# A vision tower with state-space mixing and experts: the kernel coefficient on another engine, and a new order of weight loads and last experts

**Profiler page.** One profiled execution on the slowest core, in us unless ns is written; L12 is line 12 of the kernel. 1 busy time (PEld: TensorE's weight loads), 2 busy tenths in 40 slices (PEclk: granted clock), 3 DMA queues, 4 the chain that ended last, 5 costly groups with the idle time before them and its releaser, 6 DMA issues.

```text
span 286.5 us, 7358 instructions
## 1 busy us (share of the span) xinstructions
PE 240.0 (84%) x3077; PEld 191.9 (67%) x3077; DVE 143.7 (50%) x354; ACT 98.3 (34%) x239; POOL 143.1 (50%) x155
## 2 busy tenths in 40 slices
PE   0499944398868999798999999999999999999830
PEld 0499944243434445786888898799888888888730
DVE  1599979979872888574444335322122121122210
ACT  2788931751367334000232322322133232133210
POOL 4222680547971444427318765465554665552461
PEclk9999995558999999799999999999999999999995
DMA  7999675000111000023428766676666886656411
GB/s 220 323 332 357 240 285 211 5 5 0 49 48 39 0 0 0 2 60 101 116 84 279 262 202 213 183 273 234 191 207 220 271 271 222 212 171 228 96 19 16
DMA packets 17548, 44.72 MB, mean 156 GB/s; under 512 B 3018, under 2 KB 11332, under 8 KB 15476
## 3 DMA queue, kind: packets, MB, share of 16 engines
q1 hardware_dynamic: 12468, 40.08, 40.2%
q0 software_dynamic: 4352, 3.64, 7.4%
q10 hardware_dynamic: 704, 0.67, 0.9%
HBM read 40.67 MB, written 3.71 MB: 155 GB/s over the span
## 4 chain that ended last, share of the span: by engine, by line
PE 64%; DVE 13%; POOL 9%; issue 5%; DMA 3%; ACT 2%; POOLq 1%; SPq 0%; DVEq 0%
PE bank L1207 11%; PE fw L1187 10%; PE fw L1195 9%; PE fw L1189 8%; PE bank L1176 5%; DMA Wr<-in_W 3%; PE bank L1216 3%; PE fw L1083 2%; PE fw L1081 2%; PE fw L1082 2%; DVE RB L767 2%; PE bank L1133 2%; PE bank L966 1%; PE bank L1093 1%; POOL rs L398 1%
## 5 line engine op out<-in xcount | busy, mean ns | idle before, releaser
L506 POOL DMA_INDIRECT out<-co,idn x32 | 48.3, 1510 | 54.1 <-DVE co L929 33.3
L921 DVE TENSOR_TENSOR conv<-conv,fw 128x444 f32<-128x444 f32 x32 | 19.8, 617 | 60.1 <-ACT conv L645 58.1
L497 POOL DMA_INDIRECT co<-x3d,idm x32 | 37.4, 1168 | 23.2 <-DVE scs L904 9.2
L1187 PE MATMUL fw<-conv,ring 128*128 128x148 f32 x192 | 41.3, 297 | 3.0 <-issue 1.9
L1189 PE MATMUL fw<-conv,ring 128*128 128x148 f32 x192 | 39.9, 289 | 0.0
L645 ACT ACTIVATE conv<-fw 128x444 f32<-128x444 f32 x32 | 17.3, 540 | 61.6 <-PE fw L1197 61.6
L1207 PE MATMUL bank<-ring,conv 128*32 128x192 f32 x768 | 34.6, 328 | 1.3 <-DVE co L929 1.3
L1187 PEld LDWEIGHTS fw<-conv,ring 128*128 128x128 f32 x192 | 30.1, 190 | 4.8 <-issue 2.9
L398 POOL TENSOR_TENSOR rs<-ve,half 112x4 f32<-112x4 f32 (+3 forms) x14 | 15.2, 1087 | 31.5 <-DVE ve L719 17.1
L1189 PEld LDWEIGHTS fw<-conv,ring 128*128 128x128 f32 x192 | 30.3, 190 | 0.0
L1207 PEld LDWEIGHTS bank<-ring,conv 128*32 128x32 f32 x768 | 23.8, 110 | 6.9 <-DVE co L929 1.5
(11 more groups left out here) (188 smaller groups left out, 435.3 us busy)
## 6 DMA issues: line engine op xcount, KB each, us to landing
ring<-in_Wexp SPq DMA_DIRECT2D x16, 1152.0 KB
ring<-in_Wexp SPq DMA_DIRECT2D x16, 576.0 KB, 3.9
RA<-in_xT SPq DMA_DIRECT2D x2, 1344.0 KB, 15.5
ring<-in_xtok SPq DMA_DIRECT2D x2, 672.0 KB, 8.6
ring<-in_xtok SPq DMA_DIRECT2D x1, 1344.0 KB, 17.3
RA<-in_xT SPq DMA_DIRECT2D x1, 1008.0 KB, 18.6
wsh<-in_Wsh SPq DMA_DIRECT2D x1, 864.0 KB, 15.0
x3d<-u SPq DMA_DIRECT2D x5, 168.0 KB, 2.1
```

Of the source, the lines that this page charges most:

```text
L497: g_.indirect_dma_start(out=xg[0:n, e % 2, hf, :], out_offset=None, in_=x3d, in_offset=row_list(idm[0:n, e, hf:hf + 1])).then_inc(gath[e % ...
L506: g_.indirect_dma_start(out=out_rows, out_offset=row_list(idn[0:n, e, hf:hf + 1]), in_=ob[0:n, e % 2, hf, :], in_offset=None, compute_op=A ...
L921: v.tensor_tensor(hT[:, k, 3 * hf:3 * hf + 3, :].rearrange("p f c -> p (f c)"), sg[:, hf, :], bank[2 * hf + 1][:, 0:3 * CAP], ALU.mult).th ...
L1187: t_.matmul(G[:, c], w[:, WG + a:WG + a + P], xgT[:, k, 0, :], start=(f % 3 == 0), stop=False, skip_group_check=True)
```

**Timings so far.**

| what | value |
|---|---|
| median of 3 runs | 289.43 us (288.62 to 290.38) |
| profiled execution: time, span | 288.27 us, 286.5 us |
| TensorE busy | 240.0 us (84%) |
| VectorE busy | 143.7 us (50%) |
| GpSimd busy | 143.1 us (50%) |
| ScalarE busy | 98.3 us (34%) |
| chain that ended last, by engine | TensorE 64%, VectorE 13%, GpSimd 9% |
| third block of patches (1344 KB): issue, time to landing | 4.09 us, 17.3 us |
| last rows product of expert 15: start, length | 272.62 us, 2.16 us |

**Task.**

```python
# tokens: 32 images, 36 patches of 768 values each, width 192, and a class token: 37 rows an image
h = layernorm(patches(x)) @ W + b
h = concat(cls, layernorm(h)) + pos
# state-space layer: 192 channels, 64 poles each
A = A_re + 1j * A_im
A_bar = exp(delta * A)
coef = C_mat * (A_bar - 1.0) / A * B_mat
K = einsum('dn,dnl->dl', coef, exp(delta * A * l))      # l = 0..36
h = h + causal_convolution(layernorm(h), K)             # by FFT
# experts: 16, each takes its 148 best tokens of 1184
x = layernorm(h)
scores = sigmoid(x @ gate_weight.T)
for e in range(16):
    xg = x[top_148(scores[:, e])]
    y[ids] += (silu(xg @ Wg[e].T) * (xg @ Wu[e].T)) @ Wd[e].T * score
h = h + y + shared_expert(x)
```

**Modification.** The reciprocal of the squared pole moves to VectorE's first wait for patches. The coefficient's operations move from GpSimd to VectorE. SyncE asks for the gate and up weights of an expert before the down weights of the one ahead of it. At the end, TensorE does expert 14's down product before expert 15's gate and up products, and splits these and the down product of expert 15 into halves.

```diff
@@ -292,7 +292,7 @@
 
         v_own, p_own = sem("v_own"), sem("p_own")
 
-        names = """pool_const ww_ps csum_done wc dim_done theta_done E_done frac_done sin_done zpow co_done
+        names = """pool_const ww_ps csum_done wc dim_done theta_done E_done frac_done sin_done co_done
             HV_done bp_done k7_ps k7_sb k_st kf_ps kf_done stats1 rs1 mean_done ssq_done z_done z_used mv2_done rs2 n2_done mv3_done rs3 u_done
             f_ps pr_done yf_done y_ps y_used mv4_done rs4 x3_done x3T_ps x3T_out
             x3_st sc_ps sc_out cand_s cnt_s cond_s J_s add_s tn_s T_s st_ps st_out R_done tb_ps eq_done a_ps seq_done
@@ -366,15 +366,26 @@
             for c, e in ((0, 64), (64, NLAST)):
                 sp.dma_start(flat[(NT - 1) * NP + c:(NT - 1) * NP + e, :],
                              h[c:e, NT - 1, :]).then_inc(s["base_st"], 16)
-            with sp.Fori(0, E // 2 - 1) as i:
-                for k in range(2):
-                    sp.wait_ge(s["gu_done"], i * 4 + 2 * k + 2)
-                    sp.dma_start(ring[:, k, 0:WD], Wexp[bass.ds(i * 2 + k + 2, 1), :, 0:WD].rearrange(
+            sp.wait_ge(s["gu_done"], 2)
+            sp.dma_start(ring[:, 0, 0:WD], Wexp[2, :, 0:WD]).then_inc(ld_gu[0], 16)
+            with sp.Fori(0, E // 2 - 2) as i:
+                for k in (1, 0):
+                    e = i * 2 + 2 - k
+                    sp.wait_ge(s["gu_done"], i * 4 + 6 - 2 * k)
+                    sp.dma_start(ring[:, k, 0:WD], Wexp[bass.ds(e + 2, 1), :, 0:WD].rearrange(
                         "o p w -> (o p) w")).then_inc(ld_gu[k], 16)
-                    sp.wait_ge(s["o_done"], i * 2 + k + 1)
-                    sp.dma_start(ring[:, k, WD:WLEN], Wexp[bass.ds(i * 2 + k + 2, 1), :, WD:WLEN].rearrange(
-                        "o p w -> (o p) w")).then_inc(ld_wd[k], 16)
+                    sp.wait_ge(s["o_done"], e)
+                    sp.dma_start(ring[:, 1 - k, WD:WLEN], Wexp[bass.ds(e + 1, 1), :, WD:WLEN].rearrange(
+                        "o p w -> (o p) w")).then_inc(ld_wd[1 - k], 16)
+            sp.wait_ge(s["gu_done"], 2 * (E - 2))
+            sp.dma_start(ring[:, 1, 0:WD], Wexp[E - 1, :, 0:WD]).then_inc(ld_gu[1], 16)
+            for e in (E - 3, E - 2):
+                sp.wait_ge(s["o_done"], e)
+                sp.dma_start(ring[:, (e + 1) % 2, WD:WLEN], Wexp[e + 1, :, WD:WLEN]).then_inc(ld_wd[(e + 1) % 2], 16)
 
         @block.gpsimd
         def _(pool):
@@ -405,7 +416,6 @@
 
             pool.wait_ge(ld_ssm, 16)
             Are, Aim, Bm, Cm, dl = (ssm[:, i, :] for i in range(5))
-            zr, zi = VA[:, S_RE, :], VA[:, S_IM, :]
             c = lambda i: co[:, i, :]
             own(g_.tensor_tensor(c(3), Are, Are, ALU.mult))
             own(g_.tensor_tensor(c(4), Aim, Aim, ALU.mult))
@@ -428,16 +438,6 @@
             g_.tensor_tensor(bp, bp, posr, ALU.add).then_inc(s["bp_done"], 1)
             inv_std(0, *GROUPS[1], "stats1", "rs1", shift=False)
             inv_std(1, *GROUPS[0], "mv2_done", "rs2")
-            pool.wait_ge(s["zpow"], 1)
-            own(g_.tensor_tensor(c(2), zr, ones[:, 0:1].to_broadcast([P, D]), ALU.subtract))
-            own(g_.tensor_tensor(c(6), zi, Aim, ALU.mult))
-            own(g_.tensor_tensor(c(7), zi, Are, ALU.mult))
-            own.settle()
-            own(g_.tensor_tensor(c(8), c(2), Are, ALU.mult))
-            own(g_.tensor_tensor(c(9), c(2), Aim, ALU.mult))
-            own.settle()
-            own(g_.tensor_tensor(c(8), c(8), c(6), ALU.add))
-            g_.tensor_tensor(c(9), c(9), c(7), ALU.subtract).then_inc(s["co_done"], 1)
             pool.wait_ge(s["ssq_done"], NT - ACT_STATS)
             own(g_.tensor_scalar(ve[:, 0, ACT_STATS:NT], ssq[:, ACT_STATS:NT], 1.0 / PD, EPS, ALU.mult, ALU.add))
             own.settle()
@@ -677,7 +677,9 @@
             with act.Fori(3, E // 2 - 1) as i:
                 step(i * 2 + 1, 1)
                 step(i * 2 + 2, 0)
-            step(E - 1, 1, last=True)
+            copy_rest(E - 2, 0)
+            silu(E - 1, 0)
+            silu(E - 1, 1)
             copy_rest(E - 1, 1, last=1)
 
         @block.vector
@@ -744,6 +746,10 @@
 
             dve.wait_ge(ld_xk[0], 16)
             patch_stats(0, 2)
+            dve.wait_ge(s["co_done"], 1)
+            own(v.reciprocal(co[:, 3, :], co[:, 3, :]))
+            own.settle()
+            own(v.tensor_tensor(co[:, 5, :], co[:, 5, :], co[:, 3, :], ALU.mult))
             dve.wait_ge(ld_xk[1], 16)
             patch_stats(2, 4)
 
@@ -753,10 +759,6 @@
                 v.scalar_tensor_tensor(Wc[:, c, :], Wr[:, c, :], vec[:, 0, c:c + 1], csum[:, :],
                                        ALU.mult, ALU.add).then_inc(s["wc"], 1)
 
-            dve.wait_ge(s["co_done"], 1)
-            own(v.reciprocal(co[:, 3, :], co[:, 3, :]))
-            own.settle()
-            own(v.tensor_tensor(co[:, 5, :], co[:, 5, :], co[:, 3, :], ALU.mult))
             dve.wait_ge(ld_t, 16)
             dve.wait_ge(s["ww_ps"], 2)
             v.tensor_tensor(cbias[:, :], bank[6][0:TP, 0:D], brow, ALU.add).then_inc(s["wc"], 1)
@@ -776,12 +778,22 @@
 
             dve.wait_ge(s["E_done"], 1)
             dve.wait_ge(s["sin_done"], 2)
-            v.tensor_tensor(VA[:, 20:22, :], VA[:, 20:22, :], Eb[:, 1:2, :].to_broadcast([P, 2, D]),
-                            ALU.mult).then_inc(s["zpow"], 1)
+            own(v.tensor_tensor(VA[:, S_RE:NSLOT, :], VA[:, S_RE:NSLOT, :], Eb[:, 1:2, :].to_broadcast([P, 2, D]),
+                                ALU.mult))
+            own.settle()
+            own(v.tensor_tensor(co[:, 6:8, :], VA[:, S_IM:NSLOT, :].to_broadcast([P, 2, D]), ssm[:, 0:2, :],
+                                ALU.mult))
+            for j in range(2):
+                own(v.scalar_tensor_tensor(co[:, 8 + j, :], VA[:, S_RE, :], -1.0, ssm[:, j, :], ALU.add, ALU.mult))
+            own.settle()
+            own(v.tensor_tensor(co[:, 8, :], co[:, 8, :], co[:, 7, :], ALU.add))
+            own(v.tensor_tensor(co[:, 9, :], co[:, 9, :], co[:, 6, :], ALU.subtract))
 
             for a, b, e in ((1, S_HI, 1), (S_HI + 1, S_SW, S_HI + 1), (S_SW + 1, S_RE, S_HI + 1)):
                 own(v.tensor_tensor(VA[:, a:b, :], VA[:, a:b, :], Eb[:, e:e + b - a, :], ALU.mult))
-            dve.wait_ge(s["co_done"], 2)
+            own.settle()
             own(v.scalar_tensor_tensor(co[:, 10, :], co[:, 8, :], cst[:, C_SIG:C_SIG + 1], co[:, 5, :],
                                        ALU.mult, ALU.mult))
             own(v.tensor_tensor(co[:, 11, :], co[:, 9, :], co[:, 5, :], ALU.mult))
@@ -952,7 +964,10 @@
             with dve.Fori(3, E // 2 - 1) as i:
                 step(i * 2 + 1, 1, scat=i * 64 - 32)
                 step(i * 2 + 2, 0, scat=i * 64)
-            step(E - 1, 1, scat=32 * (E - 3))
+            dve.wait_ge(s["scat"], 32 * (E - 3))
+            outputs(E - 2, 0)
+            hidden(E - 1, 1, 0)
+            hidden(E - 1, 1, 1)
             dve.wait_ge(s["scat"], 32 * (E - 2))
             outputs(E - 1, 1)
 
@@ -1199,6 +1214,26 @@
                     if f % 3 == 2:
                         mm.then_inc(s["gu_done"], 1)
 
+            def gate_up_half(k, hf):
+                G, U = bank[2 * hf], bank[2 * hf + 1]
+                w = ring[:, k, :]
+                for f in range(3):
+                    c = slice(f * CAP, (f + 1) * CAP)
+                    a = (3 * hf + f) * P
+                    t_.matmul(G[:, c], w[:, WG + a:WG + a + P], xgT[:, k, 0, :], start=(f == 0), stop=False,
+                              skip_group_check=True)
+                    t_.matmul(U[:, c], w[:, WU + a:WU + a + P], xgT[:, k, 1, :], start=(f == 0), stop=False,
+                              skip_group_check=True)
+                for f in range(3):
+                    c = slice(f * CAP, (f + 1) * CAP)
+                    a = WK + (3 * hf + f) * P
+                    t_.matmul(G[:, c], w[D2:P, a:a + P], xgT[D2:P, k, 1, :], start=False, stop=(f == 2),
+                              skip_group_check=True)
+                    mm = t_.matmul(U[:, c], w[0:D2, a:a + P], xgT[0:D2, k, 0, :], start=False, stop=(f == 2),
+                                   skip_group_check=True)
+                mm.then_inc(s["gu_done"], 1)
             def down_rows(k, a, b):
 
                 for f in range(a, b):
@@ -1256,13 +1291,24 @@
 
                 step(i * 2 + 1, 1, i * 16 + 16, i * 16 + 16, i * 32 + 64)
                 step(i * 2 + 2, 0, i * 16 + 32, i * 16 + 16, i * 32 + 64)
-            step(E - 1, 1, 16 * (E // 2), 16 * (E // 2), 0, last=True)
+            pe.wait_ge(s["h_done"], 2 * E - 2)
+            pe.wait_ge(s["ob_done"], 2 * E - 4)
+            down(0, E - 2, 16 * (E // 2))
+            pe.wait_ge(s["xgT_done"], E)
+            pe.wait_ge(ld_gu[1], 16 * (E // 2))
+            gate_up_half(1, 0)
+            gate_up_half(1, 1)
+            pe.wait_ge(ld_wd[1], 16 * (E // 2))
             pe.wait_ge(s["ob_done"], 2 * E - 2)
-            pe.wait_ge(ld_wd[1], 16 * (E // 2))
```

(7 more changed lines are left out.)

**Outcome.** Run time went down by 1.0%.

The changed kernel took 285.46 us (median of 4, 284.97 to 285.56) against 289.62 us before (now of 4 runs too); the two medians are 4.2 us apart. The ratio on record is 0.9898 with a 95% interval of 0.9856 to 0.9941, which is 2.9 us of 289.4 with an interval of 1.7 to 4.2 us. The profiled execution took 285.52 us, before 288.27; its span fell from 286.5 to 283.6 us.

A forecast was written before the change was run, and what follows sets the result against it. VectorE was taken to set the pace around the coefficient, TensorE in the expert stage, the scatters at the end. 1.1 + 1.69 + 1.4 - 2.3 = 1.9, plus zero and 1.2, makes 3.1 us: 289.4 becomes 286.3 us, range 284.0 to 288.4.

The forecast's parts named there:

- the work around the coefficient: Early part, where VectorE sets the pace: four terms summing to 1.9 us earlier, and all behind it moves along.
- the order of loads: Expert stage: gate and up weights fetched some 3.5 us earlier, but gate product's waits are for issue, none for a load; zero.
- the last experts: End of the kernel: expert 14's scatter lands near 275 us, the last begins near 276.4 instead of 277.65; 1.2 us won.
- The reciprocal: Early part: it and its product fit into VectorE's 2.48 us wait for patches; about 1.6 us freed, 1.1 counted.
- The wait for GpSimd: Early part: with the coefficient on VectorE, its wait of 1.69 us for GpSimd goes away.
- The relief of the three multiplies: VectorE behind the coefficient: 5.65 us beside GpSimd, 3.8 without; 1.4 of the 1.85 us counted, GpSimd having other work.
- The added operations: Coefficient on VectorE: five more operations, costing about 2.3 us with their settling.
- the down product's end: Last experts: expert 15's down product ends about 0.4 us later than before, TensorE doing the same work.
- The strongest way to a slower kernel: Granted clock low one more 7.2 us slice in a TensorE-bound stretch: costs 3.6 to 7 us, about 292; slower 0.05.

**Why the prediction was right, and where its steps missed.**

The forecast was 286.3 us, 3.1 us less than before: 1.9 from the work around the coefficient, nothing from the order of loads, 1.2 from the last experts. The measured median is 285.46 us, 4.2 us below that of the kernel before; the ratio of 0.9898 makes it 2.9 us (1.7 to 4.2). The spans of the two traces are 2.9 us apart too (286.5 and 283.6 us), and they split it: 2.55 won before the kernel products, 1.2 lost near 120 us, 0.9 won by the loads, 0.6 by the last experts. That the sum came out so near the forecast is luck in part, as misses in both directions met: 1.6 us were missed on one side and 1.8 on the other.

**The main cause: the coefficient left GpSimd.** It was forecast that the work around the coefficient would end 1.9 us earlier and take everything behind with it; it was 2.55 us (the first kernel product, which makes the convolution's kernel, at 44.35 us, before at 46.90). With the coefficient and its reciprocal moved and nothing else changed, the time fell by 0.5% (ratio 0.9948, 0.9896 to 0.9999) and that product started at 44.26 us. With the coefficient alone put back on GpSimd in the changed kernel, the stretch from the scaling by the pole's first power to the product took 14.28 us again in place of 12.44. That is 1.84 us of the 2.55; the rest is the reciprocal. Term by term, in the two traces:

- The reciprocal was counted at 1.1 us. The scaling started 0.72 us earlier (32.63 to 31.91), as the next patches were there at 21.71 us and not at the 21.4 counted on, and VectorE waited 0.94 us for them. Over eight traces this start lies at 31.5 to 31.9 us with the early reciprocal and at 32.6 to 33.5 without, so the step holds and its size varies; the reciprocal was not moved alone.
- The wait for GpSimd, 1.69 us, went completely.
- The relief of the three multiplies, once GpSimd no longer works beside them, was counted at 1.4 us, as GpSimd still has other work; it was 5.65 - 3.69 = 1.96 us. This was the largest gain of the four terms and it was sized too low. With GpSimd doing the same seven operations into an unread tile, the stretch took 15.48 us in place of 12.44 with nobody waiting for them. All the slowed operations of VectorE read two inputs from SBUF, the memory on the chip that both engines work in. The Trainium skill (GPSIMD Engine Reference, section 8, Key points) says that GpSimd shares its SBUF interfaces with VectorE, and that it contends with VectorE's instructions in a 2-port mode or with two SBUF inputs; by that rule, the trace agrees.
- The added operations were counted at 2.3 us; they added 1.78 us: 2.26 us from the scaling to the multiplies (31.91 to 34.17) in place of 0.48 (32.63 to 33.11). The first product of the coefficient, a short operation, takes VectorE 0.56 us for 384 columns, and GpSimd took 0.59 us for 192.

Together 0.72 + 1.69 + 1.96 - 1.78 = 2.59 us, against 2.55 measured.

**The step that failed: the order of loads counted as zero.** The prediction read that the gate product's waits were short ones for issue and none for a load. One of them, ahead of expert 7's gate product, was for its weights: 0.68 us by TensorE's products, 0.93 us by its weight loads, named "issue" in both rows. With the new order of loads alone, and TensorE's program as before, it was gone, and experts 1 to 13 took 104.83 us instead of 105.77, so 0.9 us won; all five kernels with the new order lie at 104.8 to 104.9 us. In the two other kernels with the old order, at 106.1 and 106.7 us, waits of 0.6 and 1.3 us are put down by name to the weight ring's load. In the kernel before, the gate weights of expert 7 were asked for at 176.55 us, 8.4 us before TensorE had finished its other work at 184.94; in the changed one at 170.88, 12.5 us before it took them at 183.34. It was also forecast that they would be fetched some 3.5 us earlier; set against the use it is 4.1 us. Before, the down weights of another expert were asked for at 175.68 us, 0.9 us ahead of them; that the two loads shared the way and so outlasted the lead is inferred, not shown.

**Right in mechanism, too large in size: the last experts.** 1.2 us were forecast, because the last expert's scatter would no longer stand behind the one before. It did stop standing there, but 0.6 us was won (from expert 14's first SiLU to the last scatter 19.42 us in place of 20.05; with only the order of the last experts changed 19.45). The mis-sized term is the down product's end, forecast 0.4 us later than before. Measured against the start of expert 14's SiLU, VectorE took its rows at 273.49 - 257.24 = 16.25 us in place of 274.91 - 259.49 = 15.42, so 0.83 us later: the forecast had TensorE do the same work, but from the start of expert 15's gate product, now in two halves, to the down product behind it passed 5.33 us (265.48 to 270.81), where it was 4.90 in one piece before (263.71 to 268.61). With the gate product whole again in the changed kernel TensorE waited 0.63 us behind it, and the end took 19.59 us, so that does not help. The other 0.15 us lies in the last scatter's first half, which took 1.74 us where it had 1.58; why stays open.

**What was lost on the way: 1.2 us of clock.** The strongest way to a slower kernel was said to be the granted clock, at half level from 50 to 72 us before. Windows of the trace put that stretch at 43 to 67 us (41.5 to 62 in the changed kernel), and it cost the lead nothing, as VectorE sets the pace there: 2.55 us still stood at 111 us. Behind it the clock did fall, briefly: before, the granted clock was at half level (1.2 GHz) for about 3.4 us from 118 us on, in the changed kernel for about 6.8 us from 113 us on; in both TensorE had just waited about 1 us for VectorE (0.99 and 1.00 us). From the copy of the scores to the first lists passed 10.17 and 11.38 us. This is not the change's doing as far as the traces go: with the coefficient on GpSimd the same stretch took 10.17, 10.64, 11.49 and 11.51 us in four traces, with it on VectorE 10.14, 10.14, 10.48 and 11.38. What decides it stays open.

**What to carry to other kernels.**

When the engine that sets the pace slows down while another works in the same memory, moving the other's work onto it can be a gain twice: the wait goes, and its own instructions get shorter (here 1.69 and 1.96 us against 1.78 us of added work); read it from the mean time of the same form with and without company. A wait whose releaser the profile leaves open is not proof that no transfer was late: compare the time from request to use with the time to landing, and try another order of the requests. When the end of a program is a chain of transfers that wait for each other, move the one before last forward, and price the idle and the split that this brings on the computing engine.

**What the runs showed of the hardware that was not expected.**

With GpSimd's seven operations running beside them, VectorE's short operations suffered more than its long ones: two of 192 columns took 2.58 us together where they take 0.62 without, while its three multiplies took 4.08 in place of 3.69 and GpSimd's own operations 0.50 to 0.71 us each. In the kernel before the long multiplies took 5.65 us, and two of the GpSimd operations beside them 1.59 and 1.70 us.

In three traces (those of the kernels with only the coefficient's part, only the order of loads or only that of the last experts changed) TensorE waited 2.04, 1.37 and 1.68 us for the first gathered tokens, which it did not in the five others, and then ran part of the first gate product at half clock: from that gather's copy to the first SiLU 7.40, 6.26 and 6.43 us passed in place of 4.76. The row of the first:

```profile
132.37 1.15 PE L1175 MATMUL bank<-cst,co 128*128 128x128 f32 x4 [2.04 <-DMA co<-x3d,idm]
```

No part of the change goes along with it: the kernels with none and with all of its parts are free of it. From the first lists of chosen tokens to the first SiLU passed 19.61, 17.54 and 18.03 us in place of 14.92, so the late gather and the slow product cost 2.6 to 4.7 us, as much as any part of the change is worth or more. These are the three longest of the executions traced; why the gather landed late was not tried.
